# Expert sums moved between statistics and aggregation, and an earlier start of the sort, in a gated two-stage block

## What was changed

Four things are changed. In step 4 and in steps 5 to 17 the sum of expert s-2 is made inside `round_stats`, between the statistics and `aggregate`; before it stood ahead of `round_stats` in step 4 and behind `slab_big` in the others. After the last step, `ffn_scales(0, 0, 2)` comes behind `late_sum(EARLY)` and `add_expert(STEPS - 2)` and no longer ahead of them. VectorE begins the sort two constants sooner, and GpSimd makes the triangle `below` ahead of the unit matrix `ident`; TensorE still waits for all 17. The filler products of TensorE ahead of the first normalised tile are 14 and no longer 16.

```diff
             pool.wait_ge(consts, N_CONSTS - 2)
+            g.affine_select(out=below[:], in_=ones[:], compare_op=ALU.is_gt, fill=0.0, base=0,
+                            pattern=[[1, P]], channel_multiplier=-1).then_inc(consts, 1)
             g.affine_select(out=ident[:], in_=zero[:], compare_op=ALU.not_equal, fill=1.0, base=0,
                             pattern=[[-1, P]], channel_multiplier=1).then_inc(consts, 1)
-            g.affine_select(out=below[:], in_=ones[:], compare_op=ALU.is_gt, fill=0.0, base=0,
-                            pattern=[[1, P]], channel_multiplier=-1).then_inc(consts, 1)
...
             dve.wait_ge(ids_in, 16)
-            dve.wait_ge(consts, N_CONSTS)
+            dve.wait_ge(consts, N_CONSTS - 2)
...
-            def round_stats(s, lo):
+            def round_stats(s, lo, between=None):
...
                 ins.then_inc(stats_done, 1)
+                if between is not None:
+                    add_expert(between)
                 aggregate(s + STATS1_LEAD, slot, first, last)
...
-                if lo == 4:
-                    add_expert(2)
                 if lo >= 4:
-                    round_stats(s, lo)
+                    round_stats(s, lo, s - 2 if lo < STEPS - 1 else None)
                 for n in slabs_of(s, lo):
                     slab_big(n, slab_slot(n))
-                if 5 <= lo < STEPS - 1:
-                    add_expert(s - 2)
...
             h_low(STEPS - 1, STEPS - 1)
-            ffn_scales(0, 0, 2)
             late_sum(EARLY)
             add_expert(STEPS - 2)
+            ffn_scales(0, 0, 2)
             late_round(EARLY)
...
-            for i in range(16):
+            for i in range(14):
                 t_.matmul(XT[0][:], row_hot[:, 0, :], row_hot[:, 0:KC, :].rearrange("p c i -> p (c i)"),
                           start=True, stop=True)
```

## The program it belongs to

```python
# x: (4, 512, 512) f32, 2048 tokens; ctx: (4 experts, 512, 512); gate_w, up_w: (512, 1536); down_w: (1536, 512)
def xattn(h, token_ids, W):                     # the same W = ctx serves as gate, up and down matrix
    expert = minimum(clip(token_ids, 0, 24999) // 6250, 3)
    out = zeros_like(h)
    for e in range(4):
        g = silu(einsum('bsd,fd->bsf', h, W[e]))
        u = einsum('bsd,fd->bsf', h, W[e])
        y = einsum('bsf,df->bsd', g * u, W[e])
        out = where((expert == e)[..., None], y, out)
    return out

def ffn(x):                                     # weights rounded to float8_e4m3fn
    gate = silu((x @ fp8(gate_w)) * gate_scale)
    up = (x @ fp8(up_w)) * up_scale
    return ((gate * up) @ fp8(down_w)) * down_scale

x = x + tanh(g_xattn) * xattn(layernorm(x), token_ids, ctx)
x = x + tanh(g_ffn) * ffn(layernorm(x))
```

## The kernel as it stood

| | |
|---|---|
| median of 3 runs (lowest to highest) | 401.3 us (401.26 to 402.58) |
| the profiled execution's own time | 401.23 us |
| its span in the trace | 399.5 us |
| busy, share of the span: PE / DVE / ACT / POOL | 95% / 56% / 46% / 41% |
| chain that ended last: PE / DVE / ACT / issue / POOL / DMA | 74% / 14% / 3% / 3% / 2% / 2% |

### Profiler output for the unedited kernel

The page is one execution under the profiler, slowest core; times in us unless marked ns, Lnnn a source line. Parts: engine busy times, 40 slices in busy tenths (PEclk is TensorE's granted clock), DMA queues, the critical chain, the costliest instruction groups (busy, mean ns, idle before and its releaser), DMA issues.

```text
span 399.5 us, 6082 instructions
## 1 busy us (share of the span) xinstructions
PE 378.1 (95%) x1920; PEld 183.9 (46%) x1920; DVE 222.4 (56%) x467; ACT 185.5 (46%) x297; POOL 163.0 (41%) x204
## 2 busy tenths in 40 slices
PE   3989799999999999999999999999999999999992
PEld 2445455555545544444444444444444444444460
DVE  5879978988787696787534222224222225322253
ACT  3789556879778428693432222222222222222220
POOL 4788899999899831411008000006200004400003
PEclk9999999999999999999999999999999999999998
DMA  7698973344345340760002000001100000200002
GB/s 263 181 321 181 143 213 117 89 107 107 92 117 110 80 105 2 183 163 0 0 2 79 28 0 0 2 0 54 53 0 0 0 0 28 79 0 2 0 0 105
DMA packets 40075, 29.99 MB, mean 75 GB/s; under 512 B 31192, under 2 KB 31216, under 8 KB 40048
## 3 DMA queue, kind: packets, MB, share of 16 engines
q1 hardware_dynamic: 37488, 21.26, 21.7%
q0 software_dynamic: 2560, 8.39, 6.2%
HBM read 18.11 MB, written 4.19 MB: 56 GB/s over the span
## 4 chain that ended last, share of the span: by engine, by line
PE 74%; DVE 14%; ACT 3%; issue 3%; POOL 2%; DMA 2%; SPq 1%; DVEq 0%; ACTq 0%; POOLq 0%
PE bank L1558 35%; PE bank L1572 17%; PE bank L1474 8%; PE bank L1490 6%; PE bank L1494 3%; PE bank L1398 3%; DVE stats L1066 1%; DMA X<-x2rows 1%; DVE W L1176 1%; DVE xs L1116 1%; DMA xs<-in_x,order 1%; DVE W L1285 1%; DVE xs L1379 1%; DVE row_hot L1001 1%; DVE h L1189 1%
## 5 line engine op out<-in xcount | busy, mean ns | idle before, releaser
L1558 PE MATMUL bank<-X,W 128*128 (+1 forms) x752 | 170.0, 379 | 0.1
L1558 PEld LDWEIGHTS bank<-X,W 128*128 128x128 bf16 x752 | 73.5, 98 | 88.8 <-ACT late_norms L881 0.6
L1296 DVE SCALAR_TENSOR_TENSOR cs<-bank,up_mul,cs 128x512 f32<-128x512 f32 x47 | 35.3, 751 | 107.1 <-PE bank L1558 102.3
L1572 PE MATMUL bank<-W,cs 128*128 128x512 bf16 x376 | 89.0, 379 | 0.4 <-ACT W L764 0.4
L839 ACT ACTIVATE cs<-bank,gate_mul 128x512 f32<-128x512 f32 x47 | 32.2, 685 | 75.5 <-PE bank L1558 75.5
L846 ACT ACTIVATE cs<-cs 128x512 f16<-128x512 f32 x47 | 29.5, 629 | 79.7 <-DVE cs L1296 79.7
L678 POOL TENSOR_TENSOR xs<-xs,X 128x512 f32<-128x512 f32 x12 | 15.3, 1276 | 125.2 <-DVE X L1376 124.9
L1572 PEld LDWEIGHTS bank<-W,cs 128*128 128x128 f16 x376 | 36.5, 98 | 44.0 <-issue 0.5
L1474 PE MATMUL bank<-M,X 128*128 (+1 forms) x228 | 52.5, 379 | 1.5 <-ACT X L730 0.8
L1322 DVE TENSOR_TENSOR cs<-cs 128x512 f16<-128x512 f32 x47 | 33.7, 717 | 31.4 <-ACT cs L846 31.4
L1490 PE MATMUL bank<-M,hTh 128*128 (+1 forms) x152 | 35.9, 378 | 1.5 <-DVE xs L1116 1.4
(11 more groups left out here) (173 smaller groups left out, 388.5 us busy)
## 6 DMA issues: line engine op xcount, KB each, us to landing
ws<-in_L_ffn_gate_w SPq DMA_DIRECT2D x12, 256.0 KB
ws<-in_L_ffn_up_w SPq DMA_DIRECT2D x12, 256.0 KB
ws<-in_L_ffn_down_w SPq DMA_DIRECT2D x12, 256.0 KB
cs<-in_ctx SPq DMA_DIRECT2D x2, 1024.0 KB, 6.6
X<-in_ctx SPq DMA_DIRECT2D x2, 1024.0 KB
xs<-in_x,order POOLq DMA_INDIRECT x16, 4.3
dsc<-in_L_ffn_down_scale SPq DMA_DIRECT2D x1, 256.0 KB
X<-x2rows SPq DMA_TRANSPOSE x16, 3.1
```

The source lines that it names most:

```text
L1296: v.scalar_tensor_tensor(out=fuse[:, c % 2, :], in0=UP[c % 2][:], scalar=up_mul[:, c:c + 1], in1=sg[:, c % 2, :], op0=ALU.mult, op1=ALU.mu ...
L1558: ins = t_.matmul(dst[c % 2][:].rearrange("p (t i) -> p t i", t=TPG), w, x2_group(g, part, k), start=(k == 0 and part == 0), stop=(k == KC ...
L1572: ins = t_.matmul(ACC[t][:], fuse_part(g, c, part)[:, t * P:(t + 1) * P], W8[:, down_slab(c), :], start=(c == 0 and part == 0), stop=(c == ...
```

## A guess before measuring

TensorE was taken to carry the kernel, busy 378.1 of 399.5 us. Gains of 0.3 (start), 0.95 (steps) and 0.46 (end of steps) made 1.7 us, less 0.1 for scaled weights: 399.7 us, range 398.6 to 401.3.

## On the chip

New time over old: 0.997, so close to no change.

The kernel after takes 401.1 us (median of 22 executions, 399.82 to 402.00), the kernel before, run beside it, 402.32 us (22 executions, 401.16 to 402.69): ratio 0.997, 95% interval 0.9961 to 0.9979, so 1.2 us faster (0.8 to 1.6). To read these numbers one has to know that the executions of each kernel lie in two groups some 1.1 to 1.4 us apart: before 6 of them at 401.32 and 16 at 402.42 us (medians of the groups), after 9 at 399.93 and 13 at 401.37 us.

The account below looks back on a forecast made before the run.

Parts of the forecast that it names:

- the last sum: End of the steps: moved ahead of the column scales, the sum ends before TensorE asks for it, gaining 0.46 us.
- the start: Kernel start: the sort may begin up to 0.7 us sooner, at most about 0.4 comes through; 0.3 us counted.
- the closed wait of a step: In one step, the sum placed behind the statistics ends at 75.3 us, not 78.14, closing TensorE's 0.95 us gap.
- GpSimd has room for a later preparation: In each step the aggregation comes some 0.75 us later, which GpSimd mostly has room for.
- way to the other side: Preparation 0.75 us later in 13 steps delays weight slab rounding; if a third reaches TensorE, about 402.8 us.

## Looking back

### Why the prediction was right in kind and too large

The prediction summed 0.95 us for the one step in which TensorE waited for a sum, 0.46 us for its wait for the last sum but one and 0.3 us for the start, took off 0.1, and forecast 399.7 us, 1.6 us under the 401.3 us that it had for the kernel before. Measured were 401.1 us against 402.32: 1.2 us less, with an interval of 0.8 to 1.6 (lower groups of the executions: 399.93 against 401.32, upper groups: 401.37 against 402.42).

The places were right and the sizes were not. The step that failed is the last sum: 0.46 us, less 0.1, counted as gained because a wait of TensorE closes there. With the sort begun sooner, 14 fill products and that sum moved, but no sums moved in the steps, the kernel took 401.02 us against 401.27 in the lower group: 0.25 us, no more than the start alone was expected to give. The base of the sum failed too: 401.3 us was the lower of two groups, and the median of 22 executions was 402.32.

- *The main cause: the closed wait of a step.* Right in place. Moving the sum of an expert from behind the aggregation and the weight slab floors to right behind the statistics takes away the 0.95 us for which TensorE waited at 78 us; in the trace of the changed kernel the products there have no idle time. With this move alone the executions in the lower group took 400.61 us against 401.27, 0.66 us less, the largest single share; in the upper group it was 0.25 us (402.21 against 402.46). The size was off: with the move TensorE's wait for the last sum but one, at 142 us, grew from 0.46 to 0.80 us, 0.34 us given back. With the sum behind the preparation, still ahead of the slab floors, the wait at 78 us stayed closed as well, but two others of 0.60 and 0.33 us for sums stood at 53.8 and 142 us, and no execution of 12 was under 401.39 us, against three of 12 at 400.2 to 400.3 beside it. So it seems to be the order itself, and not merely "ahead of the slab floors", that carries the gain; the medians of the two orders were alike (401.67 and 401.73).
- *The last sum ahead of the column scales, 0.46 us.* This is the term that was most mis-sized. The wait at 142 us is gone, as foretold, but TensorE was not the last to be ready behind it. At 168 to 170 us it waits for ScalarE's squares and scaled weights, and these come behind VectorE's statistics. With everything but the sums moved in the steps, VectorE ended the last sum 1.07 us sooner, but the slab rounding behind it took 1.60 us and not 1.13, and the statistics began 0.16 us sooner. TensorE went from 0.38 us ahead at 78 us to 0.99 ahead at 141 us, and was 0.23 ahead at 170 us: new waits of 0.55 and 0.19 us for the squares took the whole gain. The prediction took off 0.1 us for scaled weights that are ready no sooner; in that run the lead fell by 0.76 us. Undone from the whole change (in both with eight fill products, which compute nothing, in TensorE's idle time at 43.6 us), the last sum was worth 0.30 us, of the larger wait of 0.8 us that the moved sums make.
- *The start, 0.3 us.* Right in size. In the traces the order of the tokens was ready 0.36 to 0.49 us sooner; the first gather took 3.52 to 3.76 us with the earlier sort and 3.15 to 3.55 without, and the statistics behind it began at 13.40 to 13.72 us in six traces with it and at 13.76 to 13.90 in four without, 0.30 us sooner on average. Sort and two fill products fewer together were worth 0.29 us. That the triangle made first is worth nothing by itself, and that the two fill products fewer cost nothing, were not tested each alone; with 16 products the changed kernel was 0.22 us slower in the lower group, by three executions.
- *GpSimd has room for a later preparation.* Half right. The prediction's way to the other side was that later preparations delay GpSimd until TensorE feels it, at about 402.8 us. Something of this kind exists: with the sums moved and fill products at 43.6 us, nine of 12 executions took about 401.7 us; in the trace of one ScalarE waited 13.4 us for transposed rows, GpSimd had 6% of the chain that ended last (2% in the kernel before), and TensorE waited 1.67 us at 142.85 us. In the changed kernel itself ScalarE's waits for transposed rows were 5.0 us in four, against 3.1 in one, and did not undo the gain; no execution of it took more than 402.0 us.
- *The base.* The 401.3 us of the kernel before, the base of the sum, was the lower of two groups, in two of the three executions that were known; in the 22 beside the change it was 6. In the kernel before the upper group goes with TensorE's idle time of 2 us at 43.6 us: eight fill products there made all 12 executions 401.2 to 401.5 us. In the changed kernel the trace of an upper execution has the clock at 0.50 for 3 us behind this idle time, but with the same fill five of 12 were still in the upper group, so it is not its only cause. Group for group the change gave 1.39 and 1.05 us, both less than 1.6.
- *Luck.* That the forecast of 399.7 us lies so near the lower group of the changed kernel, 399.93, is in part luck: the two halves of the change measured apart give 0.66 and 0.25 us, 0.91 in all, and the 0.48 us that the whole gives beyond them are in no term of the sum.

What stays open: why, with the fill, kernels with the sums moved still fall into a slower alignment, and why the two halves of the change give 0.48 us less than the whole. The last is consistent with the wait of 0.8 us at 142 us that only both together remove (0.30 us with the sums moved, and nothing seen without), but was not isolated. For the first, a clock of 0.50 at 18 to 20 us, behind an earlier idle time of TensorE, was seen in one trace.

### What to carry to other kernels

A wait that ends in front of the busiest engine is worth its length only up to the next date that another engine sets; follow that engine on to its next wait, nearly 30 us further here, before the gap is counted. Moving one item forward in an in-order queue moves the others back: ask who waits for these, and whether the last use of the same queue gets its result later. And where a kernel has an idle time of TensorE near which its clock may fall, look at the spread of the executions before a median of three is taken as the base.

### What the runs showed of the hardware

- The clock behind an idle time is not the same in every execution. Behind 2.03 to 2.06 us of idle time at 43.6 us it stayed at 1.00 in the profiled executions of the kernel before and of the one with everything but the moved sums, and it was 0.50 in those of the changed kernel (46 to 49 us) and of the one with the sums alone (48 to 50 us). The two groups of these four kernels lie 1.1 to 1.6 us apart. The Trainium skill, "TensorE: Matmul & The Clock Gate", section "What's actually happening", says that the half clock is the default which activity lifts, and that the moment of change varies from run to run. The two groups here fit the second; the first was not tested by any run.
- Issuing a gather sooner beside large transfers gave back less than it was sooner. In six traces with the earlier sort it was issued 0.45 us sooner on average than in the four without, took 3.52 to 3.76 us instead of 3.15 to 3.55, and what waits for it began 0.30 us sooner on average. The three 1 MB loads of the expert matrices were under way on the same DMA engines; that they hold it up was not tried.
- A VectorE operation on one column can last as long as the GpSimd operation beside it. Timeline of the whole change with fill:

```profile
129.76 1.28 POOL L625 TENSOR_TENSOR W<-w_sum,w_big 128x512 bf16<-128x512 f32 x1
...
129.99 1.06 DVE L969 SCALAR_TENSOR_TENSOR prep<-mv,ln_mul 128x1 f32<-128x1 f32 x1
```

The median of 26 such operations in the kernel before is 0.16 us; this one ends at 131.05 us, with GpSimd's at 131.04. The Trainium skill, "SBUF — State Buffer", section "SBUF: two separate sides", describes a port pair of the two engines that one of them holds for a whole instruction; the rows agree. So where a small VectorE operation falls against GpSimd's can cost some 0.9 us or save it.
